# Kernel study: three bias rows and the position biases at other places in the DMA queue of an eight-core decoder

## Chip, cores and metric

The kernel runs on 8 cores of one Trainium2 chip, each with one batch element of the same program. The metric is device time in microseconds (us) of the slowest core, as the median of several runs.

## What is computed

A decoder with two layer groups on x of 128 tokens x 512 for each of 8 batch elements. All residual additions are to x:

```python
x = x + L0_attn(layernorm(x))             # 32 query, 8 key heads of 128, 4-bit codes with scales, rotary, causal
x = x + L0_xattn(layernorm(x), ctx, mask) # 32 heads of 128, own keys each, rmsnorm inside, position_bias added
x = x + L0_ffn(layernorm(x))              # 8 experts of rank 64, top 2
x = x + L1_attn(layernorm(x))             # 32 heads of 16 (the narrow layer), rotary, causal
x = x + L1_xattn(layernorm(x), ctx)       # 32 query, 8 key heads of 128, with bq, bkv, bo
x = x + L1_ffn(layernorm(x))              # 512 x 512, bias, low-rank adapter
```

In `L0_xattn` the scores of head h get `position_bias[h]` (128 x 128). In `L1_xattn` the values get a bias (the second half of bkv, here `bias_v`, 1024 numbers) and the output a bias `bo` (`bias_o`, 512). `L1_ffn` has `bias_ffn` (512).

## The kernel before

**Names.** The layers are `SELFATT` (0), `CROSS0` (1), `"moe"`, `NARROW` (2), `CROSS1` (3) and `"ffn"`. An attention layer goes in `STEPS` = 8 steps of `G` = 4 heads. All weights are cut into blocks of 128 x 2048 float32 (1 MB); `ORDER` lists the 77 blocks in the order in which TensorE (PE) uses them, as (layer, kind, step), with kind q, k, v or o. `NUMBER` is the place of a block in it. Some that the text names: 19 is the o block of step 6 of self-attention, 21 the last one; 23, 24, 26 and 27 are q 0, v 1, k 2 and v 2 of `CROSS0`; 53 to 55 are expert a, k 1 of `CROSS1` and expert b; 56 is q of the narrow layer; 58 its o; 59 and 60 are q 0 and q 1 of `CROSS1`.

**Weight stream.** A block is loaded in two halves of 128 x 1024 (512 KB each) into one of `RAW_SLOTS` = 5 slots of `weights_raw` (L243, in `WeightStream.load`). Block n takes the slot of block n - 5, so its load waits until that one is done with: for self-attention blocks (integer codes, dequantized in place by VectorE, DVE, at L1175) until PE has multiplied with it (wait at L234), for the others until their low parts exist (waits at L237 and L239). From `CROSS0` on a block is split into a high part, rounded by ScalarE (ACT, L256), and a low part, the rest, by GpSimd (POOL, L270) for a tile or two and by DVE (L278) for the others; PE multiplies high and low parts (L157, L162). ACT does blocks strictly in order of number, at places of its program that are given by `high(task)`: up to 3 to 5 blocks ahead of PE. The last `high` ahead of the norm in front of `CROSS0` covers block 24, the one ahead of the norm in front of `NARROW` block 60.

**Norms.** `norm` centers x on DVE (L1195), PE turns it (L655), ACT copies it to `xT` (L958 or L963), DVE makes the low part (L1206 or L1211). The first product with it is the q block's.

**The queue.** SyncE (SP) alone issues all DMAs, in the order of its program; a wait in it holds everything behind. `load(end)` issues the blocks below `end` that are not yet issued. In front of each step s of `CROSS0` the loop at L592 loads all blocks below v of that step, then sends position bias s (256 KB, L602) to one of three places of `head_mask`; from step 3 on it waits at L599 for DVE to have masked the scores of step s - 3 (`biased`, L1294), whose bias lay there. At step 1 it first waits at L595 until all code tiles are dequantized, since `bias_o` and `bias_ffn` had held scale rows until then, and sends these two rows, each spread over 128 partitions (256 KB written each, L597). At step 5 it sends `bias_v` (512 KB, L605) over `small_raw`, once this is used up (`small_ready`). `bias_v` is read by DVE when it adds it to the values of `CROSS1` (L1404, in the narrow layer); `bias_o` and `bias_ffn` by POOL (L1563), at the norm of `CROSS1` and of `"ffn"`, after `rows_loaded`.

Of the kernel before, what the change touches and what calls it, by code (L numbers as in the profile page):

```python
# [25 lines left out]
KT = D // 128  # L26
# [17 lines left out]
SELFATT, CROSS0, NARROW, CROSS1 = 0, 1, 2, 3  # L44
# [42 lines left out]
NUMBER = {block: n for n, block in enumerate(ORDER)}  # L87
CODE_NUMBER = {}
# [214 lines left out]
def decoder(nc, a, out):  # L303
    with ExitStack() as ctx:
# [3 lines left out]
        def sem(name):  # L308
            return ctx.enter_context(nc.semaphore(name))

        stream = WeightStream(nc, ctx, a["blocks"])
# [48 lines left out]
        bias_v = small_raw[:].rearrange("p k c -> p (k c)")[:, 0:NKV * HD]  # L360
# [85 lines left out]
        rope_loaded, tables_loaded, rows_loaded = sem("rope_loaded"), sem("tables_loaded"), sem("rows_loaded")  # L446
        small_loaded, causal_loaded, bias_v_loaded = sem("small_loaded"), sem("causal_loaded"), sem("bias_v_loaded")
# [11 lines left out]
        small_high, small_ready = sem("small_high"), sem("small_ready")  # L459
# [99 lines left out]
        rows = [(bias_o, "bias_o"), (bias_ffn, "bias_ffn")]  # L559

        @block.sync
        def _(sp):
            def load(end):
                for n in range(stream.next["load"], end):
                    for i, r in enumerate(SPREAD_BY_DMA):
                        if CODE_BLOCKS[r // KT] == n:
                            if i >= len(spread_rows):
                                sp.wait_ge(stream.dequantized, SPREAD_BY_DMA[i - len(spread_rows)] + 1)
                            row = a["scales0"][r // SCALE_ROWS, r % SCALE_ROWS]
                            sp.dma_start(spread_rows[i % len(spread_rows)], row.partition_broadcast(128))\  # L570
                              .then_inc(spread_loaded[i % len(spread_rows)], 16)
                    stream.load(sp, n + 1)

            sp.dma_start(ident[:], a["ident"]).then_inc(ident_loaded, 16)
            sp.dma_start(scales_raw[:, 0, :], a["scales0"][0]).then_inc(scales_loaded[0], 16)
            sp.dma_start(x[:], a["x"]).then_inc(x_loaded, 16)
            load(2)
            for to, name in ((cos0, "cos0"), (sin0, "sin0")):
                sp.dma_start(to[:], a[name]).then_inc(rope_loaded, 16)
            load(RAW_SLOTS)  # L580
            sp.dma_start(causal_raw[:], a["causal"]).then_inc(causal_loaded, 16)
            load(RAW_SLOTS + 2)
            sp.dma_start(scales_raw[:, 1, :], a["scales0"][1]).then_inc(scales_loaded[1], 16)
            load(2 * RAW_SLOTS)
            for to, name in tables:
                sp.dma_start(to[:], a[name]).then_inc(tables_loaded, 16)
            sp.dma_start(starts_i[:], a["starts"].partition_broadcast(128)).then_inc(tables_loaded, 16)
            load(2 * RAW_SLOTS + 2)
            sp.dma_start(masked_scores[:], a["contextT"]).then_inc(context_loaded, 16)
            load(3 * RAW_SLOTS - 1)  # L590
            sp.dma_start(small_raw[:], a["small"]).then_inc(small_loaded, 16)
            for s in range(STEPS):  # L592
                load(NUMBER[CROSS0, "v", s])
                if s == 1:
                    sp.wait_ge(stream.dequantized, KT * len(CODE_NUMBER))  # L595
                    for to, name in rows:
                        sp.dma_start(to[:], a[name].partition_broadcast(128)).then_inc(rows_loaded, 16)  # L597
                if s >= 3:
                    sp.wait_ge(biased, s - 3 + 1)  # L599
                if s == 2:  # L600
                    sp.wait_ge(stream.dequantized, KT * len(CODE_NUMBER))
                sp.dma_start(head_mask[:, s % 3], a["position_bias"][s]).then_inc(head_bias_loaded[s % 3], 16)  # L602
                if s == 5:
                    sp.wait_ge(small_ready, 1)
                    sp.dma_start(bias_v, a["bias_v"].partition_broadcast(128)).then_inc(bias_v_loaded, 16)  # L605
            load(BLOCKS)
            for half in range(2):
                cols = slice(half * D // 2, (half + 1) * D // 2)
                sp.wait_ge(out_ready, half + 1)
                sp.dma_start(out[:, cols], x[:, cols]).then_inc(y_stored, 16)  # L610
            sp.wait_ge(y_stored, 32)
# [3 lines left out]
        def _(pe):  # L615
# [193 lines left out]
            def turn_k(task):  # L809

                layer, _, i = task
                if layer == SELFATT:
                    pe.wait_ge(rotated, ROTATIONS[task])
                else:
                    wait_read(pe, task)
                    if layer == CROSS1 and i > 0:
                        pe.wait_ge(k_ready, K_TURNS[task] - 1)
                turn(turn0 if layer == SELFATT else turn1, k_tok, k_turned)
# [127 lines left out]
        def _(act):  # L946
# [77 lines left out]
            def read_task(task):  # L1024

                layer, kind, i = task
                if kind == "k":
                    read_projection(task, k_tok[:])
                elif kind == "v":
                    read_projection(task, v_all[:, i * D:(i + 1) * D])  # L1030
                else:
                    for _, heads in query_parts(layer, i):
                        read_projection(task, q_tok[:, cols_of(heads)], cols_of(heads))
# [702 lines left out]
```

## Time and profile before

| what | value |
|---|---|
| time, median of 3 runs | 413.93 us (410.61 to 414.94) |
| profiled execution | 411.67 us |
| its span, slowest core (core 4) | 410.1 us |
| spans of all cores, 0 to 7 | 400.5, 409.6, 399.2, 409.3, 410.1, 401.9, 407.9, 400.8 us |
| PE busy, core 4 | 372.3 us, 91% |
| DVE, ACT, POOL busy | 71%, 59%, 29% |
| DMA queue | 90.09 MB, 73.5% of 16 engines' span |

The span goes from a core's first to its last instruction. "Busy" is the time in which an engine executes; idle time of an engine that nobody waits for costs nothing. In the rows, `<-` behind a bracket names what ended an engine's idle time, and L with a number is a line of the kernel.

### The profile page before, as it was taken

To read this page: it belongs to the slowest core of one execution; us is meant where nothing else is said; L and a number is where in the kernel's file an instruction comes from. 1 tells how busy PE (TensorE), PEld (TensorE's weight loads), DVE (VectorE), ACT (ScalarE), POOL (GpSimd) and SP (SyncE) were. 2 spreads that over 40 slices of the span, in tenths; PEclk is the share of its full clock that TensorE was granted. 3 is DMA by queue.
4 is the path that set the end of the run, shared out by engine and by line. 5 is a ranking of instruction groups with operands and counts; after the bars stand their busy time and mean duration, and the time that the engine had idled before them with its cause. 6 is when DMAs were issued, how large, how long until landed. Compare 5 with 4: busy or idle time off the path is not lost.

```text
span 410.1 us, 6369 instructions; the slowest of 8 cores (399.2 to 410.1 us)
## 1 busy us (share of the span) xinstructions
PE 372.3 (91%) x1681; PEld 267.3 (65%) x1681; DVE 290.8 (71%) x441; ACT 240.1 (59%) x541; POOL 117.5 (29%) x94
## 2 busy tenths in 40 slices
PE   1899999999999687899999989897989989999996
PEld 1455555555566466688788878675568667787764
DVE  0678666787466788989878878655794468887743
ACT  4012434434764678887887978563653367888630
POOL 0012111111311111121022042654860186665401
PEclk9899999999999899999999999998997999999999
DMA  7999899999986999999999968518293056971000
GB/s 141 340 281 320 195 245 259 297 208 276 245 260 138 294 305 316 315 336 291 313 306 323 324 194 317 185 28 301 56 342 116 2 152 207 282 236 48 0 2 26
DMA packets 28754, 90.49 MB, mean 221 GB/s; under 512 B 4352, under 2 KB 5120, under 8 KB 28720
## 3 DMA queue, kind: packets, MB, share of 16 engines
q1 hardware_dynamic: 28720, 90.09, 73.5%
q8 instruction: 15, 0.25, 0.3%
q14 instruction: 19, 0.16, 0.1%
HBM read 89.81 MB, written 0.26 MB: 220 GB/s over the span
## 4 chain that ended last, share of the span: by engine, by line
PE 73%; DVE 9%; DMA 8%; issue 6%; ACT 3%; SPq 1%; DVEq 0%; POOL 0%; ACTq 0%; POOLq 0%
PE proj_bank L157 13%; PE y_bank L173 10%; PE y_bank L157 7%; PE proj_bank L173 7%; DMA weights_raw<-weights_v 6%; PE proj_bank L162 6%; PE score_bank L773 5%; PE y_bank L162 4%; PE outT_bank L795 3%; PE turn_bank L631 3%; PE probsT_bank L631 3%; DVE weights_split L278 3%; DMA weights_raw<-weights_q 2%; PE outT_bank L787 2%; PE proj_bank L626 2%
## 5 line engine op out<-in xcount | busy, mean ns | idle before, releaser
L256 ACT ACTIVATE weights_split<-weights_raw 128x1024 fp32r<-128x1024 f32 x114 | 117.0, 1054 | 38.4 <-DMA weights_raw<-weights_v 13.7
L270 POOL TENSOR_TENSOR weights_split<-weights_raw,weights_split 128x512 fp32r<-128x512 f32 x65 | 94.3, 1477 | 138.3 <-ACT weights_split L256 63.8
L278 DVE TENSOR_TENSOR weights_split<-weights_raw,weights_split 128x1024 fp32r<-128x1024 f32 (+1 forms) x89 | 116.9, 1350 | 8.7 <-ACT weights_split L256 7.8
L157 PE MATMUL proj_bank<-weights_split,xT 128*128 128x512 f32 x144 | 41.3, 433 | 6.2 <-ACT xT L958 3.8
L173 PE MATMUL y_bank<-weights_raw,v_step 128*128 128x512 f32 x88 | 45.8, 608 | 0.0
L157 PE MATMUL proj_bank<-weights_split,contextT 128*128 128x512 f32 x160 | 42.0, 404 | 1.6 <-DVE v_step L1388 1.6
L157 PE MATMUL y_bank<-weights_split,outT 128*128 128x512 f32 x144 | 37.1, 399 | 0.4 <-ACT outT L997 0.4
L157 PEld LDWEIGHTS proj_bank<-weights_split,xT 128*128 128x128 f32 x144 | 28.0, 205 | 12.5 <-issue 7.1
L157 PEld LDWEIGHTS proj_bank<-weights_split,contextT 128*128 128x128 f32 x160 | 29.6, 190 | 9.6 <-issue 3.3
L988 ACT ACTIVATE probs<-score_bank,neg_max 128x128 f32<-128x128 f32 x74 | 26.2, 368 | 15.1 <-DVE neg_max L1297 15.0
L157 PEld LDWEIGHTS y_bank<-weights_split,outT 128*128 128x128 f32 x144 | 27.1, 190 | 7.5 <-issue 1.1
L1546 POOL TENSOR_TENSOR q_tok<-direct,crossed 128x512 f32<-128x512 f32 x9 | 11.5, 1281 | 70.0 <-DVE crossed L1255 66.3
L173 PE MATMUL proj_bank<-weights_raw,v_step 128*128 128x512 f32 x64 | 31.2, 592 | 0.0
L1297 DVE TENSOR_REDUCE neg_max<-score_bank 128x4 f32<-128x512 f32 (+1 forms) x19 | 12.8, 675 | 21.0 <-PE score_bank L773 19.5
L626 PE MATMUL proj_bank<-scales,row_choice 128*128 128x512 f32 x27 | 18.5, 686 | 9.9 <-DVE scales L1413 8.6
L979 ACT ACTIVATE probsT<-probsT_bank 128x512 f32<-128x512 f32 (+1 forms) x24 | 13.8, 575 | 22.1 <-PE probsT_bank L631 22.1
L173 PEld LDWEIGHTS y_bank<-weights_raw,v_step 128*128 128x128 f32 x88 | 16.4, 195 | 10.5 <-issue 8.9
L1175 DVE SCALAR_TENSOR_TENSOR weights_raw<-weights_raw,proj_bank 128x512 f32<-128x512 int32 x27 | 18.4, 682 | 6.0 <-DMA weights_raw<-weights_k 2.2
L162 PE MATMUL proj_bank<-weights_split,contextT 128*128 128x512 f32 x80 | 22.2, 399 | 0.0
L1015 ACT ACTIVATE qT<-turn_bank 128x512 f32<-128x512 f32 x17 | 10.1, 595 | 20.5 <-PE turn_bank L631 20.5
L631 PEld LDWEIGHTS probsT_bank<-ident,probs 128*128 128x128 f32 x104 | 12.2, 142 | 14.1 <-issue 13.1
L626 PE MATMUL turn_bank<-scales,row_choice 128*128 128x512 f32 x27 | 21.0, 778 | 0.0
(222 smaller groups left out, 647.0 us busy)
## 6 DMA issues: line engine op xcount, KB each, us to landing
weights_raw<-weights_q SPq DMA_DIRECT2D x50, 512.0 KB, 9.5
weights_raw<-weights_o SPq DMA_DIRECT2D x50, 512.0 KB, 7.7
weights_raw<-weights_k SPq DMA_DIRECT2D x24, 512.0 KB, 12.0
weights_raw<-weights_v SPq DMA_DIRECT2D x24, 512.0 KB, 10.5
head_mask<-in_position_bias SPq DMA_DIRECT2D x8, 256.0 KB, 10.2
head_mask<-in_scales SPq DMA_DIRECT2D x6, 256.0 KB, 9.0
kT_step<-in_scales SPq DMA_DIRECT2D x4, 256.0 KB, 8.7
weights_raw<-weights_moe_a SPq DMA_DIRECT2D x2, 512.0 KB, 8.7
```

The lines of the kernel that those rows point to most:

```text
L157: pe.matmul(out, stationary(HI, kt), moving(part, kt), start=first and kt == 0 and part == HI, stop=False, skip_group_check=True)
L162: done = pe.matmul(out, stationary(LO, kt), moving(HI, kt), start=False, stop=last and kt == KT - 1, skip_group_check=True)
L173: done = pe.matmul(out, stationary(kt), moving(kt), start=first and kt == 0, stop=last and kt == KT - 1, skip_group_check=True)
L256: act.activation(self.split_tiles(n, HI, half * h, half * (h + 1)), self.raw_tiles(n, half * h, half * (h + 1)), ACT.Copy).then_inc(self.h ...
L270: pool.tensor_tensor(self.split_tiles(n, LO, t, t + 1), self.raw_tiles(n, t, t + 1), as_f32(self.split_tiles(n, HI, t, t + 1)), ALU.subtra ...
L278: dve.tensor_tensor(self.split_tiles(n, LO, a, z), self.raw_tiles(n, a, z), as_f32(self.split_tiles(n, HI, a, z)), ALU.subtract).then_inc( ...
L626: pe.matmul(bcast_bank(r), row_choice[:, row:row + 1].broadcast_to([128, 128]), scales[:, r // SCALE_ROWS, :], start=True, stop=True).then ...
L631: last = pe.transpose(bank[:, h * 128:(h + 1) * 128], tok[:, h * 128:(h + 1) * 128], ident[:])
L773: last = pe.matmul(bank[:, h * 128:(h + 1) * 128], qT[:, h, :], keys, start=not masks, stop=True, skip_group_check=True)
L979: act.activation(probsT[:, cols_of(heads)], turned_probs(layer, s, part)[0][:, cols_of(heads)], ACT.Copy)\
L988: last = act.activation(probs_slot(layer, s)[:, h * S:(h + 1) * S], src[:, h * S:(h + 1) * S], ACT.Exp, bias=neg_max[:, slot(layer, s), h: ...
L1175: dve.scalar_tensor_tensor(raw, raw.bitcast(I32), 8.0, row, ALU.subtract, ALU.mult)\
```

## The change

Only SP's program changes, none of its transfers in size. The wait at L595 and the two rows leave step 1; `bias_v` leaves step 5. All three rows are sent after block 59, `bias_v` first. From step 2 on, position bias s is sent after three more blocks (v and q of step s and k of step s + 1; in step 7 v, q and an o block), and its waits (L599, L601) with it.

```diff
             for s in range(STEPS):
-                load(NUMBER[CROSS0, "v", s])
-                if s == 1:
-                    sp.wait_ge(stream.dequantized, KT * len(CODE_NUMBER))
-                    for to, name in rows:
-                        sp.dma_start(to[:], a[name].partition_broadcast(128)).then_inc(rows_loaded, 16)
+                load(NUMBER[CROSS0, "v", s] + 3 * (s >= 2))
                 if s >= 3:
                     sp.wait_ge(biased, s - 3 + 1)
                 if s == 2:
                     sp.wait_ge(stream.dequantized, KT * len(CODE_NUMBER))
                 sp.dma_start(head_mask[:, s % 3], a["position_bias"][s]).then_inc(head_bias_loaded[s % 3], 16)
-                if s == 5:
-                    sp.wait_ge(small_ready, 1)
-                    sp.dma_start(bias_v, a["bias_v"].partition_broadcast(128)).then_inc(bias_v_loaded, 16)
+            load(NUMBER[CROSS1, "q", 0] + 1)
+            sp.wait_ge(small_ready, 1)
+            sp.dma_start(bias_v, a["bias_v"].partition_broadcast(128)).then_inc(bias_v_loaded, 16)
+            for to, name in rows:
+                sp.dma_start(to[:], a[name].partition_broadcast(128)).then_inc(rows_loaded, 16)
             load(BLOCKS)
```

On SP, at the start of `CROSS0`: the first row below stands behind block 23; the next weight rows are v 1 (block 24), q 1, k 2, v 2, q 2 and k 3, two halves each (`x2`). A line with - is only in the kernel before, one with + only in the changed one.

```order
-L597 DMA bias_o<-in_bias_o 128x512
-L597 DMA bias_ffn<-in_bias_ffn 128x512
-L602 DMA head_mask<-in_position_bias 128x512
+L598 DMA head_mask<-in_position_bias 128x512
 L243 DMA weights_raw<-weights_v 128x1024 x2
 L243 DMA weights_raw<-weights_q 128x1024 x2
 L243 DMA weights_raw<-weights_k 128x1024 x2
-L602 DMA head_mask<-in_position_bias 128x512
 L243 DMA weights_raw<-weights_v 128x1024 x2
 L243 DMA weights_raw<-weights_q 128x1024 x2
 L243 DMA weights_raw<-weights_k 128x1024 x2
+L598 DMA head_mask<-in_position_bias 128x512
```

The two rows are gone from here, position bias 1 keeps its place, and position bias 2 has moved behind v 2, q 2 and k 3.

On SP, in front of the narrow layer: `weights_o` is block 58, the q rows are blocks 59 and 60, `weights_v` is block 61.

```order
 L243 DMA weights_raw<-weights_o 128x1024 x2
-L243 DMA weights_raw<-weights_q 128x1024 x4
+L243 DMA weights_raw<-weights_q 128x1024 x2
+L601 DMA small_raw<-in_bias_v 128x1024
+L603 DMA bias_o<-in_bias_o 128x512
+L603 DMA bias_ffn<-in_bias_ffn 128x512
+L243 DMA weights_raw<-weights_q 128x1024 x2
 L243 DMA weights_raw<-weights_v 128x1024 x2
```

The three rows now stand between blocks 59 and 60.

## Rows read from the trace of the kernel before

**Rows 1.** Cores (span us, mean TensorE clock); PE's 40 slices of the page.

```profile
core 2: 399.2 us, clock 0.991
core 4: 410.1 us, clock 0.973
PE   1899999999999687899999989897989989999996
```

**Rows 2.** Chain that ended last: start us, us, what.

```profile
126.60 3.45 PE y_bank L173 x8
131.94 13.93 DMA weights_raw<-weights_v
```

**Rows 3.** Timeline of SP, core 4: start us, us, what.

```profile
123.27 0.33 SPq L597 DMA_DIRECT2D bias_o<-in_bias_o  x1
123.65 0.79 SPq L597 DMA_DIRECT2D bias_ffn<-in_bias_ffn  x1
124.49 0.42 SPq L602 DMA_DIRECT2D head_mask<-in_position_bias  x1
125.01 1.93 SPq L243 DMA_DIRECT2D weights_raw<-weights_v  x2
182.28 0.33 SPq L605 DMA_DIRECT2D small_raw<-in_bias_v  x1
```

**Rows 4.** SP's waits, 110 to 150 us: total us, times, longest.

```profile
SPq L595 <- DVE weights_raw L1175: 7.6, 1, 7.6
```

**Rows 5.** Window, core 4: busy us by engine, clock, DMA share, GB/s.

```profile
126.00:128.00 2.00, 2.00 (x7) 1.11 (x6) 1.75 (x2) 2.00 (x3) 1.15 (x1) 1.00 0.73 69
```

**Rows 6.** DMAs of L597, issue to landing: core 4, then core 5.

```profile
DMA to landing us min/median/max: 5.8/7.1/8.4
DMA to landing us min/median/max: 3.2/4.0/4.7
```

**Rows 7.** Timeline of ACT, core 4, with [idle before <-releaser].

```profile
134.25 1.06 ACT L256 ACTIVATE weights_split<-weights_raw 128x1024 fp32r<-128x1024 f32 x1 [6.20 <-DMA weights_raw<-weights_v]
```

**Rows 8.** Timeline of PE, core 4.

```profile
121.69 1.02 PE L173 MATMUL y_bank<-weights_raw,v_step 128*128 128x512 f32 x2
133.11 0.60 PE L631 MATMUL turn_bank<-ident,k_tok 128*128 128x128 f32 x4
137.53 2.75 PE L157 MATMUL proj_bank<-weights_split,xT 128*128 128x512 f32 x8 [3.83 <-ACT xT L958]
168.43 2.11 PE L157 MATMUL proj_bank<-weights_split,contextT 128*128 128x512 f32 x8 [1.65 <-DVE v_step L1388]
205.48 1.13 PE L787 MATMUL outT_bank<-probsT,v_step 128*128 128x128 f32 x8 [1.27 <-ACT probsT L979]
```

**Rows 9.** Timeline of PE, core 2, the same two places.

```profile
131.39 0.60 PE L631 MATMUL turn_bank<-ident,k_tok 128*128 128x128 f32 x4
163.66 2.11 PE L157 MATMUL proj_bank<-weights_split,contextT 128*128 128x512 f32 x8 [0.47 <-DVE v_step L1388]
```

**Rows 10.** Timeline of ACT, core 4, later in CROSS0.

```profile
202.54 1.07 ACT L256 ACTIVATE weights_split<-weights_raw 128x1024 fp32r<-128x1024 f32 x1 [0.70 <-DMA weights_raw<-weights_o]
```

**Rows 11.** SP, core 4: timeline, then a row of the chain.

```profile
262.01 12.34 SPq L243 DMA_DIRECT2D weights_raw<-weights_q  x4
273.97 6.40 DMA weights_raw<-weights_q
```

**Rows 12.** Windows, core 4, columns as in rows 5.

```profile
268.00:270.00 2.00, 2.00 (x9) 1.62 (x9) 1.29 (x9) 0.28 (x1) 0.00 (x0) 0.90 0.00 0
```

**Rows 13.** Timelines of ACT and DVE, core 4.

```profile
280.45 1.06 ACT L256 ACTIVATE weights_split<-weights_raw 128x1024 fp32r<-128x1024 f32 x1 [0.16 <-DMA weights_raw<-weights_q]
301.43 0.68 DVE L1404 TENSOR_TENSOR v_all<-proj_bank,small_raw 128x512 f32<-128x512 f32 x1
```

**Rows 14.** One window of cores 4 and 5, columns as in rows 5.

```profile
132.00:172.00 40.00, 29.95 (x145) 23.70 (x144) 34.39 (x45) 29.81 (x50) 5.36 (x5) 0.96 0.99 307
132.00:172.00 40.00, 33.65 (x168) 26.59 (x166) 37.49 (x49) 31.78 (x54) 5.36 (x5) 0.96 0.99 320
```

## Prediction

> **What bounds the kernel now.** I read the cores first, then the page's slices, the chain of waits, SP's timeline, and PE and ACT around the place that the chain names. All eight cores run the same program, and the slowest counts. Core 4 takes 410.1 us, core 2 takes 399.2 [rows 1]. PE is busy nine tenths or more in most slices and dips to 6 to 8 tenths in the 14th to 17th, 133 to 174 us (a slice is 410.1/40 = 10.25 us), and a little less here and there from the 24th on [rows 1]. There the chain leaves PE: after the o products of self-attention (126.60) it goes through SP into a load of a v block that takes 13.93 us [rows 2]. So at the start of CROSS0 a slow core waits for weights.
>
> Why they are late stands in SP's rows. SP waits 7.6 us at L595, until the last code tile is dequantized [rows 4]; only then does it send bias_o, bias_ffn and position bias 1, and behind them, at 125.01, block 24, the v block of step 1 [rows 3]. Meanwhile the DMA engines do little: from 126 to 128 us they are busy 0.73 of the time but move 69 GB/s [rows 5], against 307 in the stretch after 132 [rows 14]. The two row loads take 5.8 and 8.4 us on core 4, and 3.2 and 4.7 on core 5 [rows 6]. ACT takes blocks in order, and block 24 stands ahead of the norm's xT in its program. ACT idles 6.20 us for it until 134.25 [rows 7], while PE's transposes for the norm are done at 133.71 and the product of q 0 starts at 137.53 after 3.83 us without work [rows 8].
>
> **The change, part 1: the two rows and the wait leave the second layer.** Block 24 now waits only for its slot. That belongs to the o product of step 6, whose last matmuls end at 121.69 + 1.02 = 122.71 us [rows 8]. It is issued at about 122.8 and not at 125.01, 2.2 us sooner, with 0.26 + 0.26 MB of rows no longer in front, and with position bias 1 sent earlier, while SP formerly stood waiting. A half block into a quiet queue lands 6.40 us after its issue [rows 11]. The second half is issued some 0.4 us behind the first, so it lands at about 129.6; if position bias 1 is still moving, 0.26 MB at 307 GB/s adds 0.9, 130.5. ACT needs 1.06 us for a half, so it is done at 131.6 at the latest, before the transposes are (133.71). The wait for block 24 should go altogether.
>
> What it is worth I take from core 2, where block 24 came in time. From the k transposes to the v 2 product, core 2 takes 163.66 - 131.39 = 32.27 us [rows 9], core 4 takes 168.43 - 133.11 = 35.32 [rows 8]. The difference, **3.05 us**, is less than the 3.83 of the first wait, since DVE's low parts and the softmax queue up next whatever the DMAs do: core 2 still waits 0.47 us for DVE at that product. From above, both waits of core 4 there could go, 3.83 + 1.65 = 5.48 us. From below, only the freed bytes count, 1.7 us (second rival).
>
> **Part 2: later in CROSS0.** bias_v leaves too (0.52 MB, sent at 182.28 [rows 3]) and each position bias from step 2 on goes behind v, q and k. Those blocks then come 0.26 MB / 307 GB/s = 0.85 us sooner. The wait for the slot of a position bias (L599) no longer holds v, q and k up, only o and what follows. A slot comes free when the scores of three steps earlier are masked, and by then the three blocks have mostly been waiting for slots of their own, so I expect no new wait. The position bias itself is needed two to three steps after it is sent and has that as cover; would it be gone, DVE would stand at its masking for what is left of a landing, at most some 8 us, which I do not expect. PE's one large wait in this stretch is 1.27 us at 205.48 [rows 8], for ACT, which had waited 0.70 us for an o block at 202.54 and shorter times beside it [rows 10]. With 1.05 MB fewer bytes by then (3.4 us of the queue at 307 GB/s), against blocks wanted 3 us sooner, I take all of it: **1.27 us**. From below nothing, from above the same.
>
> **Part 3: the rows arrive in the narrow layer's approach.** bias_v, bias_o and bias_ffn, 1.05 MB, now go between block 59 and block 60. SP's four q halves run from 262.01 to 274.35 [rows 11]: block 59 near the start, block 60 at the end, when GpSimd has made the low tiles of the expert block. The engines are idle from 268 to 270 [rows 12]. The three are queued at about 263 behind blocks 58 and 59, start when those end, about 267.5, and need 1.05 MB / 307 GB/s = 3.4 us: over by 271, before block 60 is issued. First need: bias_v at 301.43 [rows 13], so they are never late themselves. Block 60 matters, since ACT takes it ahead of a norm, at 280.45 for the second half [rows 13], as with block 24. At core 4's bias_ffn pace, 0.26 MB in up to 8.4 us [rows 6], the three would take much longer; bounds 0 and, at 69 GB/s, the price in the third rival. I take **0.2 us**, near the lower end, since the queue is otherwise empty and core 5 landed its rows in 3.2 and 4.7 us.
>
> **Sum.** 410.1 - 3.05 - 1.27 + 0.2 = 406.0 us of span. The profiled execution took 411.67, so 1.6 lies around its span: 407.6. Its time lies 2.3 below the median of the three runs, 413.93; the same 4.1 off that median gives 409.8. I predict the middle, 408.7. The fast cores, which hardly waited, stay near 400 and do not set the end.
>
> **First rival: block 24 is late for another reason.** The row loads are slow on core 4 and quick on core 5 [rows 6] though the program is one; if the slow cores crawl at this time whatever they load, block 24 crawls too and only its earlier issue counts, of which the wait may keep 2.2 us and the later stages half of that: gain 1.1, 410.6 from the profiled time. For it: the difference of the cores. Against: core 4 moves 307 GB/s in the stretch behind the rows [rows 14]; the 69 GB/s [rows 5] stand only where the rows are under way.
>
> **Second rival: cores share what feeds the queue.** From 132 to 172 us cores 4 and 5 move 307 and 320 GB/s with the engines full, 627 together [rows 14]. If such a sum is a ceiling for two cores, an earlier start of one takes from the other, and only the bytes taken out before 172 count: 2 x 0.52 MB / 627 GB/s = 1.7 us, 410.0. Against it: at 126 us core 4 was far from that rate.
>
> The Trainium skill (HBM Reference, Access) says that the two cores of a pair share one stack, about 358 GB/s each when both stream. The trace has 307 and 320, near but below; which cores are pairs no row shows. By that figure the same bytes would be worth 1.05 / 0.716 = 1.5 us.
>
> **Third rival, slower: the rows crawl in front of block 60.** If the three rows move at the 69 GB/s of [rows 5], 1.05 MB takes 15.2 us from 267.5, to 282.7. Block 60 lands behind them: 282.7 + about 6 instead of 280.4, some 8 us late, and ACT stands, with the norm behind it and PE behind that. With the 4.3 gained before, 411.67 + 4 = 415.7. It decides against the change from a delay of 4.3 us, that is when the rows take over 11 us. For it: rows 5 and 6; against: fewer other transfers are under way then, and nothing stands behind the rows for 6 us.
>
> **How the numbers follow.** A measurement of this kernel tells about 1% (4.1 us) from no change. Chances: forecast 0.65, first rival 0.13, second 0.15, third 0.07. The forecast lies at the 1% line itself; its waits can give 5.48 + 1.27 = 6.75, so three quarters of its chance lie over the line, 0.50 in all. The rest of it and the first two rivals give 0.43 within 1%; slower has 0.07. The range goes from 411.67 - 6.75 = 404.9 to 413.5, which takes in the first two rivals from the median's side (413.93 - 1.1 = 412.8) with a little over; the forecast's own is 405 to 411.
>
> **What would show it.** Right: ACT goes from its last low-numbered block to block 24 before 131 us and then waits for PE; the product of q 0 starts at about 133.9 on core 4; v 2 about 3 us sooner; block 60's landing unchanged against its issue. Wrong: block 24 lands after 132; ACT's wait for block 60 grows by more than 1 us; DVE waits for a position bias.

## Result and profile after

| | us, median | lowest to highest | runs |
|---|---|---|---|
| before | 413.77 | 410.61 to 445.22 | 10 |
| changed | 409.45 | 407.06 to 450.28 | 10 |

The ratio is 0.9895, 95% interval 0.987 to 0.992: 1.05% faster. The interval lies below 1, but it reaches across the line of 1%. Each kernel had one disturbed run (445.22 and 450.28), which the ratio leaves out. That is the result on one chip. On two others the same kernel came out slower than the kernel before, by 2.3 and 1.9% in the ratio and by 1.7 and 0.3% in the medians of all runs; the experiments are mostly about that.

The profiled execution took 409.74 us. The cores first, as in [rows 1], then PE's slices on the page (of core 6, now the slowest):

```profile
core 2: 401.6 us, clock 0.979
core 4: 398.9 us, clock 0.987
core 6: 408.2 us, clock 0.979
PE   1889999999999896899999989886989898999996
```

Core 4 fell from 410.1 to 398.9 us, 11.2 us in this one pair of executions. The stage of part 1 explains 3.5 of them; 1.9 stand before it already, since the k transposes start at 131.18 instead of 133.11. The 14th to 17th slice, 133 to 174 us, stood at 6, 8, 7, 8 and now stand at 8, 9, 6, 8: the first dip is filled, the 6 is a wait for the softmax that comes below. The 28th slice, from 277 us, went from 7 to 6; that is block 60, below too. SP on core 4 (start, us, what), to be held against [rows 3]:

```profile
113.03 0.57 SPq L598 DMA_DIRECT2D head_mask<-in_position_bias  x1
120.85 1.56 SPq L243 DMA_DIRECT2D weights_raw<-weights_v  x2
```

Position bias 1 now leaves 7.8 us ahead of block 24, which is issued as soon as its slot is free. ACT, core 4, at block 24 [rows 7], then PE, core 4, at the places of [rows 8] with the softmax between them:

```profile
127.43 1.06 ACT L256 ACTIVATE weights_split<-weights_raw 128x1024 fp32r<-128x1024 f32 x1 [0.34 <-DMA weights_raw<-weights_v]
131.22 0.62 ACT L956 ACTIVATE xT<-turn_bank,ln_weight 128x128 fp32r<-128x128 f32 x2 [2.73 <-PE turn_bank L653]
```

```profile
131.18 0.60 PE L629 MATMUL turn_bank<-ident,k_tok 128*128 128x128 f32 x4
131.99 2.06 PE L157 MATMUL proj_bank<-weights_split,xT 128*128 128x512 f32 x8 [0.21 <-ACT xT L956]
151.61 0.63 PE L629 MATMUL probsT_bank<-ident,probs 128*128 128x128 f32 x4 [2.62 <-DVE probs L1311]
162.96 2.12 PE L157 MATMUL proj_bank<-weights_split,contextT 128*128 128x512 f32 x8 [1.63 <-DVE v_step L1386]
```

ACT waits for PE and no longer for the DMA, and q 0 starts 0.81 us behind the k transposes instead of 4.42. The later waits, for the softmax and for DVE, stay. On core 6 the first of them is larger (before, it was 2.28 to 2.37 us on all cores):

```profile
135.71 0.60 PE L629 MATMUL turn_bank<-ident,k_tok 128*128 128x128 f32 x4
136.52 2.09 PE L157 MATMUL proj_bank<-weights_split,xT 128*128 128x512 f32 x8 [0.21 <-ACT xT L956]
156.15 1.08 PE L629 MATMUL probsT_bank<-ident,probs 128*128 128x128 f32 x4 [3.94 <-DVE probs L1311]
168.32 2.11 PE L157 MATMUL proj_bank<-weights_split,contextT 128*128 128x512 f32 x8 [1.46 <-DVE v_step L1386]
```

Core 6's span is 9.3 us longer than core 4's. It comes late to this stage: its k transposes start 4.5 us after core 4's. From them to v 2 it takes 32.61 us, core 4 31.78; before, 35.32 and 32.27 on cores 4 and 2 [rows 8, 9]. The other 3.9 us come behind v 2.

Then the narrow layer's approach on core 6: SP, ACT, a row of the chain, and PE.

```profile
260.91 0.39 SPq L601 DMA_DIRECT2D small_raw<-in_bias_v  x1
261.35 1.04 SPq L603 DMA_DIRECT2D bias_o<-in_bias_o  x1
262.43 0.94 SPq L603 DMA_DIRECT2D bias_ffn<-in_bias_ffn  x1
271.51 0.81 SPq L243 DMA_DIRECT2D weights_raw<-weights_q  x2
```

```profile
278.52 1.06 ACT L256 ACTIVATE weights_split<-weights_raw 128x1024 fp32r<-128x1024 f32 x1 [5.00 <-DMA weights_raw<-weights_q]
```

```profile
271.94 7.75 DMA weights_raw<-weights_q
```

```profile
281.25 3.06 PE L157 MATMUL proj_bank<-weights_split,xT 128*128 128x512 f32 x8 [2.46 <-ACT xT L961]
```

Before, PE's last row had this counterpart on core 4 (on core 6 the wait was 1.20 us):

```profile
281.93 3.63 PE L157 MATMUL proj_bank<-weights_split,xT 128*128 128x512 f32 x8 [1.24 <-ACT xT L963]
```

bias_ffn takes 11.9 us to land here, at 274.3, that is 2.8 us behind the issue of block 60. Block 60's second half takes 7.75 us where it took 6.40 [rows 11], and PE stands 2.46 us for the norm where it stood 1.24.

### The profile page after: what moved, and what is told of

Its sections match the earlier page's. It is cut to its first block, busy times and chain, and to the rows that moved or that the text cites. A ratio compares the mean times of both kernels' runs of the same rounds, so it can differ in the third digit from the quotient of the medians.

```text
span 408.2 us, 6368 instructions; the slowest of 8 cores (398.9 to 408.2 us)
## 1 busy us (share of the span) xinstructions
PE 371.2 (91%) x1681; PEld 265.9 (65%) x1681; DVE 289.0 (71%) x441; ACT 239.7 (59%) x541; POOL 117.2 (29%) x94
## 4 chain that ended last, share of the span: by engine, by line
PE 73%; DVE 9%; DMA 7%; issue 5%; ACT 3%; SPq 1%; DVEq 0%; POOL 0%; ACTq 0%; POOLq 0%
PE proj_bank L157 13%; PE y_bank L173 8%; PE y_bank L157 7%; PE proj_bank L173 7%; PE proj_bank L162 7%; DMA weights_raw<-weights_q 5%; PE score_bank L771 5%; PE y_bank L162 4%; DVE weights_split L278 4%; PE turn_bank L629 4%; PE outT_bank L793 3%; PE probsT_bank L629 3%; PE outT_bank L785 2%; DMA weights_raw<-weights_k 2%; ACT weights_split L256 1%
## 5 line engine op out<-in xcount | busy, mean ns | idle before, releaser
L157 PE MATMUL proj_bank<-weights_split,contextT 128*128 128x512 f32 x160 | 42.1, 404 | 2.7 <-DVE v_step L1386 1.5
L173 PE MATMUL y_bank<-weights_raw,v_step 128*128 128x512 f32 x88 | 44.5, 592 | 0.0
L157 PE MATMUL proj_bank<-weights_split,xT 128*128 128x512 f32 x144 | 38.5, 411 | 3.8 <-ACT xT L961 2.5
L157 PE MATMUL y_bank<-weights_split,outT 128*128 128x512 f32 x144 | 38.4, 410 | 1.8 <-POOL weights_split L270 1.3
L157 PEld LDWEIGHTS proj_bank<-weights_split,contextT 128*128 128x128 f32 x160 | 29.1, 188 | 11.1 <-issue 5.1
L157 PEld LDWEIGHTS y_bank<-weights_split,outT 128*128 128x128 f32 x144 | 27.6, 194 | 9.4 <-issue 2.9
L157 PEld LDWEIGHTS proj_bank<-weights_split,xT 128*128 128x128 f32 x144 | 26.2, 192 | 9.5 <-issue 4.7
L624 PE MATMUL proj_bank<-scales,row_choice 128*128 128x512 f32 x27 | 18.2, 674 | 11.5 <-DVE scales L1411 8.5
L629 PE MATMUL probsT_bank<-ident,probs 128*128 128x128 f32 x104 | 16.5, 281 | 6.0 <-DVE probs L1311 5.6
```

The source lines that it names most:

```text
L157: pe.matmul(out, stationary(HI, kt), moving(part, kt), start=first and kt == 0 and part == HI, stop=False, skip_group_check=True)
L173: done = pe.matmul(out, stationary(kt), moving(kt), start=first and kt == 0, stop=last and kt == KT - 1, skip_group_check=True)
L624: pe.matmul(bcast_bank(r), row_choice[:, row:row + 1].broadcast_to([128, 128]), scales[:, r // SCALE_ROWS, :], start=True, stop=True).then ...
L629: last = pe.transpose(bank[:, h * 128:(h + 1) * 128], tok[:, h * 128:(h + 1) * 128], ident[:])
```

## A second clock, by pairs of cores

The first experiments gave times that no wait explained. In them, and in those that followed, the records show cores 0 and 1, 2 and 3, 4 and 5, or 6 and 7 going together to a granted clock of 0.81 of the full 2.4 GHz at about 165 us, and staying there until about 320. Such a core has a mean clock between 0.90 and 0.94, mostly 0.91 or 0.92, and a span of 411 to 425 us (longer in e8 alone, whose waits are longer); the other pairs of the same run keep 0.97 to 0.99, and most of their cores end at 398 to 410. I call such pairs low. Since the time is that of the slowest core, one low pair sets it. The medians in the table are those of all runs; the ratios leave out most runs in which only some pairs are low. On chip 4, where 10 of the 17 runs of the kernel before have a low pair, the medians are therefore 0.3% apart (419.68 and 418.55) and the ratio says 1.9%; the count of low pairs is the better measure.

So two numbers are given for each kernel: how many pairs of all its runs were low, and the span of the slower core of a pair, mean over the pairs that were not low or otherwise disturbed (in brackets its standard error). The first tells of the clock, the second of the waits. The pairs of one run are not independent, so the errors are rather too small. The disturbed run of the first measurement, with cores 0 to 3 at a mean clock of 0.81 to 0.83 and spans of 436 to 449 us, counts in neither; nor do two pairs of e8 with a core at 0.893 or 0.897, just below the limit.

| kernel | chip | median us | ratio [95%] | low pairs | other pairs, us |
|---|---|---|---|---|---|
| changed, first measurement | 1 | 409.45 | 0.9895 [0.987, 0.992] | 0 of 40 | 405.69 (0.35) |
| before | 2 | 413.58 | | 7 of 92 | 408.21 (0.23) |
| e1, only the two rows move | 2 | 418.51 | 1.0115 [1.0037, 1.0192] | 17 of 32 | 406.39 (0.85) |
| e2, only position biases | 2 | 412.46 | 0.9992 [0.995, 1.0033] | 0 of 48 | 408.11 (0.38) |
| e3, only bias_v | 2 | 412.16 | 0.9969 [0.993, 1.0008] | 3 of 48 | 406.93 (0.33) |
| e4, rows behind block 62 | 2 | 418.57 | 1.0172 [1.0089, 1.0254] | 19 of 32 | 403.28 (0.53) |
| before | 3 | 413.95 | | 7 of 68 | 407.85 (0.33) |
| a0, changed again | 3 | 420.94 | 1.0229 [1.0166, 1.0292] | 18 of 24 | 403.92 (0.79) |
| e4b, e4 again | 3 | 418.29 | 1.0183 [1.0099, 1.0267] | 25 of 32 | 402.51 (0.96) |
| e5, wait kept | 3 | 418.66 | none formed | 24 of 44 | 403.64 (0.58) |
| e6, rows behind block 25 | 3 | 417.51 | 0.9963 [0.9917, 1.001] | 9 of 48 | 406.43 (0.38) |
| before | 4 | 418.55 | | 12 of 68 | 407.40 (0.35) |
| a1, changed, third chip | 4 | 419.68 | 1.0188 [1.0102, 1.0273] | 23 of 32 | 403.51 (1.31) |
| e9, rows stay | 4 | 412.87 | 0.9969 [0.9915, 1.0024] | 7 of 52 | 405.82 (0.33) |
| e7, plain loads | 4 | 420.33 | 1.0218 [1.0104, 1.0331] | 14 of 24 | 406.85 (0.71) |
| e8, three more rows | 4 | 427.75 | 1.0254 [1.0136, 1.0373] | 14 of 24 | 416.15 (1.02) |

## Experiments: the parts alone

e1 to e3 are the kernel before with one part of the change each, e4 is the changed kernel with the three rows at a later place. e1 moves bias_o and bias_ffn with their wait, e3 bias_v, both to where the change has them; e2 only delays the position biases.

```diff
 e1, e3: before load(BLOCKS)
+            load(NUMBER[CROSS1, "q", 0] + 1)
+            for to, name in rows: ...        # e3: bias_v
 e2
-                load(NUMBER[CROSS0, "v", s])
+                load(NUMBER[CROSS0, "v", s] + 3 * (s >= 2))
 e4: the changed kernel with
-            load(NUMBER[CROSS1, "q", 0] + 1)
+            load(NUMBER[CROSS1, "q", 2] + 1)
```

> From the kernel before, only bias_o, bias_ffn and their wait leave step 1 and go behind block 59; bias_v and the position biases stay. Forecast's theory (block 24 arrives late and holds the norm): this part carries most of the gain, 2.5 to 3.8 us of the 4.3, ratio about 0.992, and ACT's wait for block 24 is under 2 us on every core. Rival (cores share a ceiling, only bytes count): 0.52 MB of the 1.05 leave the crowded stretch, so about 1 us, ratio 0.997 to 0.998.

> From the kernel before, only the position biases from step 2 on go three blocks later; all rows stay. Forecast's theory: block 24 is as late as before, PE's wait of 3 to 4 us for the norm's xT stays on the slow cores; gain 0 to 1 us, ratio 0.998 to 1.000. Rival: the order of the position biases, with their waits in front of v, q and k, is what counts, then 2 us or more, ratio below 0.995.

> From the kernel before, only bias_v leaves step 5 and goes behind block 59. Forecast's theory: no gain at block 24; up to 1 us less waiting in steps 4 to 6 (1.7 us of queue for 0.52 MB at 307 GB/s), ratio 0.998 to 1.000. Rival (bytes alone count in the whole of CROSS0): half of the 4.3 us, ratio 0.995.

> The changed kernel, but the three rows are sent after block 62 instead of after block 59, where the queue is quiet. If the rows delay block 60 and with it ACT and a norm (core 6 of the changed kernel waits 5.00 us for block 60), ACT's wait there falls back to about 2 us and the ratio to before goes from 0.9895 to about 0.984 to 0.987. If block 60's lateness has another cause or costs nothing, the ratio stays 0.9895 within the interval.

On the pairs that keep their clock the two rows are worth 408.21 - 406.39 = 1.8 us (0.9), bias_v 1.3 (0.4), the later position biases 0.1 (0.45). e4 is 4.9 us better there than before. Yet e1 and e4 are slower than before in the time itself: more than half of their pairs are low, against 7 of 92. e2 and e3, in which PE still waits before q 0, have 3 of 96. So the times that were expected of e1 and e4 did not come. What was expected of ACT came for e1 (at most 1.81 us for block 24, on eight cores) and in part for e4 (ACT still waits up to 3.34 us for block 60, PE up to 1.38 us for the norm behind it).

## Experiments: the place of the rows, or the chip?

The changed kernel had no low pair and e4 many, though the two are one program up to 255 us and the clock falls at about 165. That speaks for the chip and against the rows' place. Next the changed kernel and e4 ran side by side on another chip, with two more: e5 is the changed kernel with the wait put back, e6 the changed kernel with bias_o and bias_ffn sent in step 2 behind blocks 24 and 25, and no longer behind block 59.

```diff
 e5, e6: the changed kernel with
+                if s == 1:                                        # e5
+                    sp.wait_ge(stream.dequantized, KT * len(CODE_NUMBER))
+                if s == 2:                                        # e6
+                    load(NUMBER[CROSS0, "q", 1] + 1)
+                    sp.wait_ge(stream.dequantized, KT * len(CODE_NUMBER))
+                    for to, name in rows: ...
```

> The changed kernel once more, beside the three below and on their chip, since e1 and e4 showed two cores next to each other at a mean clock of 0.91 in every execution and the changed kernel in none of its ten elsewhere. Theory A (the 0.81 clock from about 160 us on belongs to this chip and to kernels whose start of CROSS0 has no long wait): the changed kernel, the same as e4 up to 255 us, shows it here as often as e4, about half of the neighbouring pairs, and its time is 416 to 420. Theory B (it belongs to the placement of the rows in e1 and e4): it stays at 409 to 410 here, ratio 0.989.

> e4 again, beside the changed kernel. On pairs of cores at full clock the slower core takes about 403 us, 2 to 3 us less than in the changed kernel (whose rows delay block 60). Theory A: on a chip that does not lower the clock the ratio is about 0.983; on one that does, the time is 418 as before, as is the changed kernel's. Theory B: e4 is at 418 whatever the changed kernel does.

> The changed kernel with the wait for the last code tile kept in front of position bias 1, but without rows there: parts the 2.2 us of earlier issue from the 0.52 MB of rows. Forecast's theory: block 24 is issued at about 124 and lands at about 130.5, still in time, so nearly all of the gain stays: pairs at full clock within 0.5 us of the changed kernel. Rival (the earlier issue is what counts): PE waits 1 to 3 us for xT again and the pairs are 1.5 to 2.5 us slower than in the changed kernel.

> The changed kernel with bias_o and bias_ffn sent in CROSS0 after all, but behind blocks 24 and 25: the same bytes in the crowded stretch, only not ahead of block 24. Forecast's theory: the norm is not held up, PE's wait for xT stays at 0.2 us and the pairs at full clock stay within 1 us of the changed kernel. Rival (bytes or the rows' slow packets count wherever they are): k 2 and v 2 land late, and 1.5 to 3 us of the gain are lost.

The changed kernel itself is slower than before on this chip (ratio 1.023, medians 1.7% apart), with 18 of 24 pairs low; e4 again is like it. So the low clock does not hang on whether the rows stand behind block 59 or 62.

e5 also settles which half of part 1 worked. SP still waits at L595 on core 4:

```profile
SPq L595 <- DVE weights_raw L1175: 7.9, 1, 7.9
```

and still sends block 24 in time, with ACT waiting 1.41 us for it:

```profile
121.03 0.86 SPq L243 DMA_DIRECT2D weights_raw<-weights_v  x2
126.79 1.06 ACT L256 ACTIVATE weights_split<-weights_raw 128x1024 fp32r<-128x1024 f32 x1 [1.41 <-DMA weights_raw<-weights_v]
```

Block 24 leaves at 121.03, in the changed kernel at 120.85 (core 4): the wait ends about when the slot of block 24 comes free anyway. PE waits 0.21 us before q 0 on all eight cores. It was the rows that made the block late. The pairs that keep their clock gain as much as with the whole change, 407.85 - 403.64 = 4.2 us.

In e6 PE no longer waits before q 0 but behind it, on four cores for 1.93 to 4.37 us. ACT and PE, core 6 (start, us, what):

```profile
141.68 2.26 ACT L256 ACTIVATE weights_split<-weights_raw 128x1024 fp32r<-128x1024 f32 x2 [5.81 <-DMA weights_raw<-weights_k]
144.66 1.09 PE L632 MATMUL turn_bank<-ident,q_tok 128*128 128x128 f32 x4 [4.37 <-ACT q_tok L973]
```

Here the forecast's theory failed and the rival came: the rows now stand in front of block 26 (k 2), ACT waits 5.81 us for that one, and the other pairs gain 407.85 - 406.43 = 1.4 us (0.5), 2.5 (0.9) less than in the changed kernel. So the two rows cost time in both places of this stretch that were tried, each time through the block behind them. The low pairs are 9 of 48, near the kernel before (7 of 68) and far from the kernels without the rows in this stretch.

## Experiments: what the rows cost, and what keeps the clock up

On a fourth chip ran the changed kernel again (a1); e9, all of the change but the two rows and their wait; e7, before with two plain loads of the same size in the rows' place; e8, the changed kernel with three more rows.

```diff
 e7: the kernel before with
-                        sp.dma_start(to[:], a[name].partition_broadcast(128))...
+                        sp.dma_start(to[:], a["position_bias"][0].rearrange("p h k -> p (h k)"))...
 e8: the changed kernel with, behind block 59
+            for i in range(3):
+                sp.dma_start(head_mask[:, i]..., a["bias_o"].partition_broadcast(128))...
```

> The changed kernel again, beside the same kernel before and on the same chip as the next three. Theory G (without the wait of about 4 us at the start of CROSS0, PE works on through 130 to 170 us, and on many occasions both cores of a pair then go to a granted clock of 0.81 until about 280 us): a third or more of the pairs with a mean clock under 0.95, the ratio between 1.00 and 1.03, and the undisturbed pairs near 404 to 406 us against about 408 before. Theory O (the low clock belonged to the occasion of the earlier measurement): at most one pair in ten, ratio 0.985 to 0.993 as in the first measurement.

> The two rows and their wait stay at step 1; bias_v goes behind block 59 and the position biases three blocks later, as in the change. Theory G: the late block 24 and PE's wait before q 0 stay, so the pairs with a mean clock under 0.95 stay as rare as before (at most one in ten), and the gain is that of part 2 and of bias_v alone: 0 to 1.5 us, ratio 0.995 to 1.000. Rival (any edit that makes the stretch from 150 us on denser brings the low clock, the position biases and bias_v too): a third or more of the pairs under 0.95 and a ratio of 1.00 or above.

> The kernel before, with the two broadcast rows at step 1 replaced by two plain loads of the same 262 KB each, of position bias 0 instead of bias_o and bias_ffn (so the output lacks these two biases); wait, place and bytes are as before. If the broadcast form is what is slow (69 GB/s at a DMA share of 0.73 in the kernel before): the two land in about 2 us instead of up to 8, block 24 reaches ACT by about 131 us, PE's wait before q 0 goes, and by theory G the low clock comes in a third or more of the pairs. If only the bytes and the wait make block 24 late: ACT is released at 134 to 135 us as before, PE waits 3 to 4 us before q 0, the time is within 1 us of before and the low clock stays rare.

> The changed kernel with three more broadcast rows (0.79 MB, into tiles that nobody reads any more) sent behind block 59, ahead of bias_v and block 60. If part 3 is hidden by the 10 us that block 60 waits for its buffer anyway (as the prediction has it): block 60 is issued within 1 us of where the changed kernel issues it and ACT's wait for it grows by at most 1.5 us; time within 1.5 us of the changed kernel beside it. If rows in front of block 60 crawl at the pace of those at step 1 and hold it up: ACT's wait for block 60 grows by 4 to 8 us, and so does the time.

**a1** has 23 of 32 pairs low, so the low clock did not belong to one occasion. **e9** has 7 of 52, about as few as the kernel before beside it (12 of 68), and keeps PE's wait (core 4):

```profile
136.66 2.08 PE L157 MATMUL proj_bank<-weights_split,xT 128*128 128x512 f32 x8 [3.44 <-ACT xT L958]
```

Its other pairs gain 1.6 us (0.5); the rival, that any denser stretch brings the low clock, falls.

**e7** lies between its two cases. In the window from 126 to 128 us of e7's core 4 (us, busy us by engine, clock, DMA share, GB/s, as in [rows 5]), the plain loads and what follows move 256 GB/s, where the broadcasts moved 69 at nearly the same DMA share:

```profile
126.00:128.00 2.00, 2.00 (x7) 0.99 (x6) 2.00 (x2) 1.74 (x2) 0.84 (x1) 1.00 0.80 256
```

The two land in 4.9 and 5.2 us there instead of 5.8 and 8.4 [rows 6]. ACT has block 24 at 132.71 instead of 134.25, and PE's wait before q 0 falls from 3.83 to 2.31 us:

```profile
135.72 2.07 PE L157 MATMUL proj_bank<-weights_split,xT 128*128 128x512 f32 x8 [2.31 <-ACT xT L958]
```

So the form counts, and with the bytes and SP's wait left as they were a part of PE's wait stays. In the other pairs no gain is shown, 407.40 - 406.85 = 0.6 us (0.8). With the wait before q 0 at 0.4 to 2.3 us on the eight cores, 14 of 24 pairs are low. How it looks stands in one run of e7, where core 6 was low and core 4 was not. First core 4, then core 6:

```profile
152.00:172.00 20.00, 16.72 (x73) 13.70 (x72) 16.86 (x22) 16.20 (x33) 2.98 (x2) 0.83 1.00 330
165.00:320.00 155.00, 144.65 (x763) 115.59 (x762) 122.02 (x186) 109.04 (x231) 49.99 (x35) 1.00 0.74 242
```

```profile
152.00:172.00 20.00, 18.32 (x86) 15.44 (x87) 18.46 (x21) 16.88 (x28) 3.00 (x2) 0.83 1.00 327
165.00:320.00 155.00, 151.95 (x712) 126.05 (x711) 113.25 (x171) 104.29 (x221) 46.84 (x34) 0.81 0.80 239
```

Both have a mean of 0.83 from 152 to 172 us; then core 4 has its full clock back and core 6 stays at 0.81 for 155 us. Its PE is busy longer and does less, 712 matmuls instead of 763. One matmul of L157 takes 440 ns instead of 402 (groups from 172 to 256 us; behind the bar us in all, mean ns of one, us idle before), cores 4 and 6:

```profile
L157 PE MATMUL proj_bank<-weights_split,contextT 128*128 128x512 f32 x80 | 20.8, 402 | 0.0
```

```profile
L157 PE MATMUL proj_bank<-weights_split,contextT 128*128 128x512 f32 x78 | 22.8, 440 | 0.0
```

**e8** shows that the rows do crawl in front of block 60. ACT and PE on core 2, to be held against 5.00 and 2.46 us above:

```profile
283.38 1.06 ACT L256 ACTIVATE weights_split<-weights_raw 128x1024 fp32r<-128x1024 f32 x1 [11.51 <-DMA weights_raw<-weights_q]
286.10 3.75 PE L157 MATMUL proj_bank<-weights_split,xT 128*128 128x512 f32 x8 [10.66 <-ACT xT L966]
```

The six transfers (1.84 MB) are issued from 257.68 on, the last at 260.97, and that one lands 18.2 us later, at 279.2: 1.84 MB in 21.5 us, 85 GB/s with a part of block 59 beside it. Block 60, issued at 268.31, stands behind them. The other pairs of e8 take 416.15 us, 12.6 more than those of a1, where 4 to 8 had been expected.

## Why the prediction was right, and what it left out

The time on the first chip, 409.45, is 0.75 us off the 408.7 predicted, the drop 4.3 us where the sum had 4.1. Where the clock stayed up the sum also held elsewhere: 407.85 - 403.92 = 3.9 us (0.9) and 407.40 - 403.51 = 3.9 (1.4). But these come from 5 and 7 pairs, and the terms were not all right: the first was too large, the cost too small, and that the time as a whole came out faster was in part the luck of the first chip.

**Part 1** (3.05 us). The cause was right: block 24, late behind the rows, and ACT's order. (The load in [rows 2] is not block 24 but v 2, issued three blocks later; it is the rows of SP and ACT that name block 24.) ACT had block 24 before 131 us on core 4, q 0 started 0.8 us behind the transposes as forecast, and from the transposes to v 2 core 4 took 3.54 us less. In the whole kernel it was worth less: 1.8 us (0.9) alone, or 3.9 - 1.6 = 2.3 (1.4) as what the change has beyond e9. The 3.05 was the difference of two cores in one execution, and half of the cores, one of each pair, had block 24 almost in time before (PE waits 0.2 to 0.9 us there, 3.3 to 3.8 on the others). The steps saw block 24 held by the wait at L595 and by the rows; e5 leaves the wait in and loses nothing.

**Part 2** (1.27 us). PE's wait at 205.48 is gone on core 4, and e9 gives 1.6 us (0.5); cores 3 and 5 have a wait of that kind of 1.15 and 1.11 us at 186 to 187 instead. But the prediction gave bias_v and the position biases one answer. Alone, bias_v has all of it, 1.3 us, and the position biases 0.1: a transfer that is only put three blocks back takes no bytes out of the full queue, which fits, though no run was made to test it. No row of DVE on cores 0, 4 and 6 has it waiting for a position bias.

**Part 3** (cost 0.2 us). This term was mis-sized. The step had the rows start at about 267.5, behind the weights, and be over by 271. They moved among the weights from their issue on, slowly, and the last landed at 274.3 on core 6. PE's wait for that norm is 2.46 us on core 6, which ended last, where it was 1.20 on the same core before, so about 1.2 us. Not all of that need be the rows': over all cores this wait reaches 2.46 us in the three executions of the changed kernel, 1.38 in e4 and e4b, and 1.72 in e2, which has no rows there at all. e4 and e4b, with the rows behind block 62, have other pairs 0.6 and 1.4 us faster than the changed kernel (403.28 and 402.51 against 403.92); with errors near 1 us that agrees and does not prove it.

**The rivals.** Block 24 did not crawl for a reason of its own (first). Bytes alone (second) do not do it, by e7: the same bytes in another form take 1.5 us off core 4's wait. By e6 the place alone does not do it either: with the two rows behind block 25 most of the gain is lost. How much of that is the form and how much the bytes, no run parts. The share of 358 GB/s that the prediction takes from the Trainium skill stands in HBM Reference under Specifications (TRN2); the 307 and 320 GB/s of [rows 14] lie below it. The third had its mechanism right, rows at some 80 GB/s in front of block 60 (1.05 MB in 13.4 us on core 6, 85 GB/s in e8); three of them overrun the 10.6 us before block 60 is issued by 2.8, six by 10.9 (core 2 of e8).

**What it left out.** The prediction looked for cost in waits and kept PE's clock out of the sum and of the rivals. Taking the two rows from in front of block 24, and with them PE's wait at the start of CROSS0, brought the low pairs: with both as before, 36 of 376 pairs (before, e2, e3, e9), without, 140 of 220 on three chips (e1, e4, e4b, e5, a0, a1, e8), and 0 of 40 on the first chip. That it is PE's wait that matters, and not the slow rows themselves, is argued and not shown: every kernel with few low pairs has the two broadcast rows in this stretch (e6 too), and every other one off the first chip lacks them there (e7 has plain loads, and still a wait on seven cores). A low pair of the changed kernel takes some 13 us longer, three times the gain. The 0.07 for slower held for one chip and was far too small for chips at large.

**What stays open.** Whether it is the rows, the length of one wait, its place, or how the two cores of a pair lie to each other that keeps the clock up. In the kernel before, one core of each pair waits 3.3 to 3.8 us before q 0 and the other at most 0.9; in e7 seven of the eight wait 1.1 to 2.3. The sum of PE's waits in the 15 us behind the k transposes does not order the kernels (added up from the rows of all cores and averaged, 4.6 us in e7 and 4.4 in the kernel before). Why the first chip showed none is open too. No kernel here was shown better than before on more than one chip; e9, on one chip, gives 1.6 us on pairs with the full clock without more low ones, but its ratio does not exclude 1.

## What to carry to other kernels

A gap in PE's work may be cheaper than it looks: here the kernels in which it was filled had the low clock in 140 of 220 pairs on three chips. After filling one, read the granted clock of every core in every run, on more than one chip, before the gain is booked. Send broadcast rows into a stretch in which no transfer behind them is waited for, and price them by what such rows moved in the trace (69 to 85 GB/s here), not by the queue's rate. Here what left the full stretch gave time back, and what was only moved within it (the position biases) gave none.

## What the runs showed of the hardware

The granted clock has a level of 0.81, held for some 155 us by both cores of a neighbouring pair while another pair can be free of it. The Trainium skill (TensorE: Matmul & The Clock Gate, Seeing it yourself) tells of a peak-current limit at 13/16 of the clock, 0.8125, that takes a whole die once three of its cores run dense matmuls. The level agrees with the 0.81 of the rows. The extent does not: in the run of e7 above, cores 6 and 7 were at a mean of 0.916 and 0.913 while cores 4 and 5 of the same die kept 0.992 and 0.981.

```profile
core 4: 404.0 us, clock 0.992
core 5: 400.3 us, clock 0.981
core 6: 415.0 us, clock 0.916
core 7: 417.0 us, clock 0.913
```

A broadcast row of 2 KB to 128 partitions, 262 KB, landed in 3.4 to 8.4 us in front of block 24 (kernel before, cores 0, 2, 4 and 6), a plain load of the same size in its place in 2.5 to 5.2 (e7, the same cores); the DMA share on core 4 from 126 to 128 us was 0.73 and 0.80.
